# Attention steps: the products with the values between the scores of the pair's two heads

## The diff under test

The call of `values(t - 1)` moves from behind the loop over k into it, behind the second maximum and the extra product.

```diff
             for t in range(-LEAD, ALL):
                 for k in range(4):
                     if t >= 0:
                         score(t, k // 2, k % 2)
                     if t + LEAD < ALL:
                         maximum(t + LEAD, k)
                     if k == 1 and extra(t):
                         product(extra(t))
-                if t >= 1:
-                    values(t - 1)
+                    if k == 1 and t >= 1:
+                        values(t - 1)
             values(ALL - 1)
```

## What the kernel has to compute

```python
x = x + 0.5 * _L1_ffn_ref(_layernorm(x), ...)
x = x + _L1_attn_ref(_layernorm(x), L1_attn_w_qkv, L1_attn_b_qkv, L1_attn_w_proj, L1_attn_b_proj)
x = x + 0.5 * _L1_ffn_ref(_layernorm(x), ...)

def _L1_attn_ref(x, w_qkv, b_qkv, w_proj, b_proj):
    ...
    scores = jnp.einsum('bqhd,bkhd->bhqk', q, k) * scale
    attn = jax.nn.softmax(scores, axis=-1)
    out = jnp.einsum('bhqk,bkhd->bqhd', attn, v).reshape(B, N, C)
    return out @ w_proj + b_proj
```

## The kernel as it stood

| | |
|---|---|
| time, median of 3 runs | 2541.01 us (2537.59 to 2547.51) |
| the profiled execution | 2550.77 us, span 2548.7 us |
| PE busy | 1872.0 us, 73% |
| DVE busy | 1911.7 us, 75% |
| ACT busy | 1227.2 us, 48% |
| first and last score matmul of the attention | 1729.3 and 2504.1 us |

### Profiler output for the unedited kernel

How to read it: one execution, slowest core, us unless ns; L and a number is a source line. 1 busy time by engine, 2 the same in 40 slices (tenths; PEclk the granted TensorE clock), 3 DMA queues, 4 the chain that set the end, 5 groups by cost and what they waited for, 6 DMA issues and landing times. The chain is left out here.

```text
span 2548.7 us, 28388 instructions
## 1 busy us (share of the span) xinstructions
PE 1872.0 (73%) x8237; PEld 659.4 (26%) x8238; DVE 1911.7 (75%) x2976; ACT 1227.2 (48%) x1732; POOL 1079.0 (42%) x997
## 2 busy tenths in 40 slices
PE   3390578888888888888874329149998898898995
PEld 3390222222222222222211329012222221221222
DVE  5024399999989999999898702249898799899982
ACT  1120355656555555555551002005775676676673
POOL 1525366666766666666662052632301401310101
PEclk9995777777777777777766569558998899999997
DMA  4123333333222333322230212120020020020000
GB/s 144 49 63 48 69 67 67 67 67 67 55 51 61 67 67 67 66 58 57 53 66 0 67 49 65 42 68 21 18 73 16 18 79 23 16 81 19 21 20 11
DMA packets 130396, 132.77 MB, mean 52 GB/s; under 512 B 35502, under 2 KB 79842, under 8 KB 130274
## 3 DMA queue, kind: packets, MB, share of 16 engines
q1 hardware_dynamic: 114658, 117.67, 19.7%
q0 software_dynamic: 4096, 8.40, 1.1%
q10 hardware_dynamic: 11520, 5.25, 0.7%
HBM read 67.68 MB, written 27.26 MB: 37 GB/s over the span
## 5 line engine op out<-in xcount | busy, mean ns | idle before, releaser
L709 POOL TENSOR_TENSOR mamba_dBu<-mamba_u_rep,mamba_Bs 128x1024 f32<-128x1024 f32 x256 | 598.9, 2353 | 297.9 <-DVE mamba_hs L1068 220.2
L1703 DVE TENSOR_REDUCE tail_top<-tail_ps_m 128x1 f32<-128x512 f32 x1024 | 638.4, 683 | 103.9 <-PE tail_ps_m L1602 97.2
L1488 ACT ACTIVATE tail_pT<-tail_ps_s 128x1024 f32<-128x1024 f32 x512 | 505.1, 1022 | 284.6 <-PE tail_ps_s L1613 283.0
L816 ACT ACTIVATE mamba_psA<-mamba_dt_rep,mamba_aneg 128x512 f32<-128x512 f32 x512 | 349.4, 688 | 455.0 <-DVE mamba_hs L1068 454.8
L1602 PE MATMUL tail_ps_m<-tail_ks,tail_qs 48*128 48x512 bf16 x1024 | 352.5, 410 | 98.6 <-DVE tail_top L1703 52.2
L943 PE MATMUL mamba_psY<-mamba_hC,mamba_sel_y 128*64 128x512 f32 x1024 | 363.4, 799 | 70.4 <-DVE mamba_hC L1077 70.4
L1068 DVE TENSOR_TENSOR_SCAN mamba_hs<-mamba_psA,mamba_dBu 128x512 f32<-128x512 f32 x256 | 298.8, 1209 | 50.9 <-POOL mamba_dBu L709 31.9
L1068 DVE TENSOR_TENSOR_SCAN mamba_hs<-mamba_psA,mamba_state,mamba_dBu 128x512 f32<-128x512 f32 x256 | 314.2, 1269 | 29.9 <-POOL mamba_dBu L709 18.9
L1077 DVE TENSOR_TENSOR mamba_hC<-mamba_hs,mamba_psC 128x1024 f32<-128x1024 f32 x256 | 306.5, 1198 | 7.2 <-issue 5.0
L1613 PE MATMUL tail_ps_s<-tail_qs,tail_ks 51*128 51x512 bf16 x1024 | 306.9, 395 | 1.2 <-ACT tail_pT L1488 1.1
L1629 PE MATMUL tail_ps_o<-tail_pT,tail_v_aug 128*9 128x512 f32 x2048 | 280.8, 622 | 0.7 <-ACT tail_pT L1488 0.7
(11 more groups left out here) (283 smaller groups left out, 2112.0 us busy)
## 6 DMA issues: line engine op xcount, KB each, us to landing
mamba_Bs<-b_rows SPq DMA_DIRECT2D x32, 1024.0 KB, 10.1
mamba_dt_rep<-mamba_part SPq DMA_DIRECT2D x64, 256.0 KB, 4.5
mamba_u_rep<-mamba_part SPq DMA_DIRECT2D x64, 256.0 KB, 4.8
moe_w<-in_L_ffn_W_dram SPq DMA_DIRECT2D x16, 512.0 KB, 7.9
q_rows<-tail_part SPq DMA_DIRECT2D x24, 256.0 KB, 3.3
k_rows<-tail_part SPq DMA_DIRECT2D x24, 256.0 KB, 3.7
tail_qs<-q_rows SPq DMA_DIRECT2D x64, 96.0 KB, 2.5
tail_ks<-k_rows SPq DMA_DIRECT2D x64, 96.0 KB, 2.5
```

Source lines behind the costliest of these rows:

```text
L709: pool.tensor_tensor(dBu[:, g % B_RING], u_rep[:, k, 2 * h:2 * h + 2, :], Bs[:, k, p:p + 1, :].broadcast_to([P, 2, W]), ALU.mult).then_inc ...
L816: act.activation(psA[:, n % A_RING], dt_rep[:, u % 2, q], ACT.Exp, scale=aneg[:, layer(u), p, q:q + 1]).then_inc(s["dA"], 1)
L1488: act.activation(pT[:, t % 2, j, :], ps_s[:, j, :], ACT.Exp, scale=SCALE).then_inc(s["prob"], 1)
L1703: v.tensor_reduce(top[:, g % 2, j, q, c:c + 1], bank(("max", k, m)), AX.X, ALU.max).then_inc(s["read_v"], 1)
```

## Measured

The kernel now needs 5.8% more time.

| | before | after |
|---|---|---|
| time, median | 2540.22 us (2537.59 to 2547.51, 4 runs) | 2686.78 us (2678.89 to 2706.55, 4 runs) |
| the profiled execution, span | 2548.7 us | 2677.2 us |
| first to last values product | 771.8 us | 903.2 us |

The ratio is 1.0584, 95% interval 1.0521 to 1.0646: slower by 147 us. The forecast was slower by 51 us, so the direction held and the size did not.

The account below looks back on a forecast made before the run. VectorE, full at 2.48 us a step, was taken to bound the kernel. The loop's +38, the product steps' +9 and the lower clock's +4 us made +51 on 2541, so 2592 us, between 2562 and 2622.

Parts of the forecast that it names:

- The loop through ScalarE: In the 165 steps without an extra unit: a newly closed loop of 2.68 to 2.74 us replaces 2.48, +38 us.
- The product steps: In 60 steps with a large product: product and values back to back, allowed 0.15 us each, +9 us.
- The clock: Stretches at the lower clock: the matmul part of the loop gets longer, about +4 us.
- The other side: In steps with products: maxima two and two feed VectorE more evenly, cancelling the 38, about 2540 us; within 0.5%: 0.07.

## Review

### Why the direction was right and the size wrong

**The loop through ScalarE: right.** The prediction was that the values, put ahead of the second head's scores, wait for the exponential just finished and hold up the next one, 2.68 to 2.74 us a step instead of 2.48. Measured: 2.69 us in clean steps. With this dependence kept but the products moved out of the way the kernel took 2594.3 us, 52 us above before. The second head's scores wait for the same exponential as the values and, standing behind them, start 0.98 us later than they could. That matmuls keep their program order is also what the Trainium skill states (TensorE: Matmul & The Clock Gate, Part 2): only weight loads are pulled ahead. The trace agrees: in a clean step the values start at 1909.48 us and the second head's scores at 1910.46. In the last 15 steps, which have no maxima, the loop was mis-sized: the step before was 2.05 us there and not 2.48, so the loop costs some 10 us and not the 3 that 0.23 a step gives (41.0 instead of 30.8 with the clock held at 2.4 GHz by repeated matmuls).

**The product steps: the step that failed.** For the 60 steps with a large product, where product and values now stand back to back, the prediction allowed 0.15 us each, +9 us. They took 291.6 us instead of 221.4. Of these 70 us 15 are the wait for a reciprocal that used to be counted one step earlier, in three steps; the other 57 steps lost 55 us, 0.97 each, and this is the main cause of the miss. The 0.15 was an allowance and not worked out: I did not follow the ring of three banks. The product takes the third bank and can start only when VectorE has read the bank before the last two maxima. From there VectorE has two maxima left, 1.24 us of work, while product and values keep TensorE away for 1.09 + 0.98 = 2.07 us. The step becomes 1.24 + 0.10 + 1.09 + 0.98 + 0.50 = 3.91 us, against 3.33 with two maxima between the two. It does not hang on the exponentials: with three buffers and the values a step older, at the same place, product steps still took 3.91 us and the kernel 2639.9 us, 98 us above before. No run changed the number of banks. With the products behind the fourth maximum, so that two maxima stand between product and values again, the step was back at 3.34 us and the kernel at 2594.3 us.

The cycle adds 3.91 - 3.33 = 0.58 us, close to what the product steps lost at 2.4 GHz: the 29 that stayed there in both traces lost 0.69 each. The 20 that newly touched 1.2 GHz lost 1.57 each.

So the main cause of the measured outcome is the place, product and values back to back: of 147 us about 98 come with it alone (the kernel with the values a step older), and about 52 with the dependence on the fresh exponential alone (the kernel with the products moved away). With both removed and the values still in mid-step 2555.1 us were left, 0.34% above before, and this remainder is in both figures. In shares of the time before, the 5.84% are 0.34 for mid-step itself, 3.51 for the place, 1.65 for the dependence, and 0.34 that come with the two together, which is within the interval of the 5.84.

**The clock: mis-sized.** For the lower clock the prediction allowed 4 us. 50 of the 256 values groups ran at 1.2 GHz after the change and 16 before; with the place alone they were 41, with the dependence alone 35, with both removed 21. So each of the two, the place and the dependence, comes with more work at the lower clock. The 54 steps that ran at 2.4 GHz before and touched 1.2 GHz after account for 85 of the 131 us between the two traces. Steps of the same kinds that stayed at 2.4 GHz in both traces lost 0.69 us (with a product), 0.25 (without), 0.70 (the last) and gained 0.23 (turns of the maxima). At these rates the 54 steps would have lost some 25 us; the other 60 are my estimate of what the clock added, not isolated by a run.

For the last 15 steps the cause is shown. They took 55.1 us, with the clock falling as TensorE's busy time fell from 4.80 to 2.83 us in 5; with three repeated matmuls per step in its idle time the clock held and they took 41.0 us, so 14 of the 24 us lost there are the clock's. In the prediction I took the clock of the kernel before as given, though the loop itself thins TensorE's work. The Trainium skill describes such a state (TensorE: Matmul & The Clock Gate, "A second HAM failure mode: psum-queue depth-cycling"): a TensorE that idles briefly but often between groups of matmuls moves back and forth between its two clock levels. The trace agrees in part: with waits of at most 1.11 us a step the granted clock went from 1.00 to 0.50, but in these last steps it fell once and stayed.

**The other side: did not come.** Maxima two and two were to feed VectorE more evenly and give back half of its 97.2 us of waiting. With the values in mid-step but a step older, and the products away from them, that wait was 100.6 us; nothing was gained.

### What to carry to other kernels

When an operation moves within an engine's program order, check two cycles, not one: the dependence cycle it closes with its producer, and, for every long operation that it becomes a neighbour of, whether the buffers ahead of the consumer last as long as the two together. Price the rarer steps by their own timeline: here parting product and values, in 60 of 256 steps, took the time from 2686.8 to 2594.3 us, 92 of the 147 lost, and the mean of the stretch hid their cycle. If the new cycle leaves TensorE idle for a part of each step, price the matmuls in it at the lower clock as well.

### What the runs showed of the hardware

- At the start of the last steps the clock fell although TensorE waited no longer than 1.11 us at a time: busy 3.42 and then 2.83 us in two stretches of 5, granted clock 1.00, then 0.96, then 0.50. At 1.2 GHz the same work made it busy 3.89 of 5, and the clock did not come back.
- Redundant matmuls in idle time made a stretch shorter: 41.0 us instead of 55.1 for the last 15 steps. One redundant matmul in each product step cost 0.04 us where the clock was 2.4 GHz in both kernels, yet 13 more of the 60 steps touched 1.2 GHz with it and 4 fewer, and the 60 took 322.7 us instead of 291.6.
- The hand-over from the end of an exponential to the start of the dependent matmul was 0.05 us.
